# Joined sums in a table by node, one program for routing, selection and feed-forward, and attention sums two tiles ahead

**Profile.** One profiled execution on the slowest core, in us unless ns is written; L12 is line 12 of the kernel. 1 busy time (PEld: TensorE's weight loads), 2 busy tenths in 40 slices (PEclk: granted clock), 3 DMA queues, 4 the chain that ended last, 5 costly groups with the idle time before them and its releaser, 6 DMA issues. The chain is left out here.

```text
span 7251.2 us, 100598 instructions
## 1 busy us (share of the span) xinstructions
PE 4802.8 (66%) x24188; PEld 3540.5 (49%) x24188; DVE 4502.6 (62%) x11156; ACT 1854.9 (26%) x4757; POOL 3610.0 (50%) x2957
## 2 busy tenths in 40 slices
PE   4646666663147667664249768868888888871398
PEld 2435655563146556563138633345555555541256
DVE  5457777773257777774543346656666666656784
ACT  0212222321012222231112112223333333330122
POOL 0368888883778888884300020055555555525200
PEclk8856666665556666665569888878888888885698
DMA  6134444441134444441100010056666666643101
GB/s 208 33 87 102 104 108 103 106 107 28 35 89 108 100 109 104 101 109 22 24 0 0 12 36 0 0 133 158 152 160 151 158 153 157 160 107 86 36 0 42
DMA packets 983338, 632.53 MB, mean 87 GB/s; under 512 B 758396, under 2 KB 893636, under 8 KB 983249
## 3 DMA queue, kind: packets, MB, share of 16 engines
q1 hardware_dynamic: 461461, 251.57, 14.3%
q0 software_dynamic: 208768, 184.76, 12.0%
q10 hardware_dynamic: 313020, 195.24, 10.1%
HBM read 408.11 MB, written 219.99 MB: 87 GB/s over the span
## 5 line engine op out<-in xcount | busy, mean ns | idle before, releaser
L947 POOL DMA_INDIRECT e_gt<-tl,srcT x1600 | 2015.8, 1260 | 498.3 <-issue 482.6
L1236 POOL DMA_INDIRECT e_gt<-th,srcT x800 | 975.3, 1219 | 716.6 <-PE e_po L1380 496.5
L1073 PE MATMUL e_pa<-e_er,e_same 125*125 125x64 f32 x3200 | 513.4, 330 | 111.6 <-DVE e_same L989 111.6
L1073 PEld LDWEIGHTS e_pa<-e_er,e_same 125*125 125x125 f32 x3200 | 512.7, 250 | 132.7 <-DVE e_same L989 112.5
L1098 PE MATMUL e_po<-e_vals,e_same 125*125 125x68 f32 x3200 | 536.6, 331 | 0.0
L1380 PE MATMUL e_po<-e_gt,e_same 125*125 125x264 f32 x1600 | 513.3, 454 | 13.9 <-ACT e_out L1417 4.9
L609 POOL DMA_INDIRECT edge_rows<-tb_own,tb_slot x100 | 121.0, 1210 | 805.5 <-DVE tb_own L521 490.2
L1098 PEld LDWEIGHTS e_po<-e_vals,e_same 125*125 125x125 f32 x3200 | 506.7, 244 | 23.9 <-issue 1.2
L1141 ACT ACTIVATE e_out<-e_po 125x272 f32<-125x272 f32 x400 | 157.5, 394 | 1073.7 <-PE e_po L1098 1064.6
L989 DVE TENSOR_SCALAR e_same<-e_dstb,dstT 125x125 f32<-125x125 int32 x1600 | 387.2, 350 | 16.8 <-DMA e_er<-edge_rows 14.8
L1417 ACT ACTIVATE e_out<-e_po 125x264 f32<-125x264 f32 x800 | 308.8, 389 | 343.1 <-PE e_po L1380 325.6
(11 more groups left out here) (567 smaller groups left out, 10747.6 us busy)
## 6 DMA issues: line engine op xcount, KB each, us to landing
e_dstb<-in_dst_dram SPq DMA_DIRECT2D x300, 437.5 KB
pieces<-e_out ACTq DMA_DIRECT2D x100, 952.0 KB
pieces<-e_out ACTq DMA_DIRECT2D x200, 252.0 KB
e_er<-edge_rows SPq DMA_DIRECT2D x200, 224.0 KB
e_gt<-tl,srcT POOLq DMA_INDIRECT x1600, 3.0
edge_rows<-zero ACTq DMA_DIRECT2D x25, 1000.0 KB, 21.1
e_dstb<-in_dst_dram SPq DMA_DIRECT2D x300, 50.8 KB
e_gt<-th,srcT POOLq DMA_INDIRECT x800, 5.1
```

The lines of the kernel that those rows point to most:

```text
L947: pool.indirect_dma_start(out=gt[k % GB][:, c, :], out_offset=None, in_=table, in_offset=bass.IndirectOffsetOnAxis(ap=m.srcT[:, k * CB + c ...
L1073: mm = pe.matmul(ps_a[:, c * rw:(c + 1) * rw], same[x.g][:, c, :], er[x.b][:, c, :], start=True, stop=True)
L1236: pool.indirect_dma_start(out=gt[k % GB][:, c, :], out_offset=None, in_=table, in_offset=bass.IndirectOffsetOnAxis(ap=m.srcT[:, k * CB + c ...
```

**Old kernel.**

| | before |
|---|---|
| time, median of 3 (lowest to highest) | 7259.27 us (7257.77 to 7286.09) |
| profiled execution, its own time / span | 7253.78 us / 7251.2 us |
| TensorE busy | 4802.8 us (66%) |
| VectorE busy | 4502.6 us (62%) |
| GpSimd busy | 3610.0 us (50%) |
| ScalarE busy | 1854.9 us (26%) |
| granted TensorE clock, mean | 0.738 |

**Computes.**

```python
# layer 0: two GATv2 layers (4 heads x 16), a mixer, then the routed feed-forward
denom = segment_sum(ex, dst)                               # sums over the edges of a node
out = segment_sum((ex / denom[dst])[:, :, None] * xl[src], dst)
...
weights = einsum('bsd,do->bso', x, wr) + br                # routed feed-forward
k = max(1, int(0.5 * s)); kk = k - 1
sel_idx = top_k(weights, k)[1][:, :kk]
y = gelu(x[sel] @ w1 + b1) @ w2 + b2                       # 256 -> 1024 -> 256
processed = zeros_like(x).at[sel_idx].set(y * weights[sel])
...
# layer 1: one GAT layer (8 heads x 32) with self loops, and a linear attention
kv_mod = einsum('bhni,bhnj,bhne->bhije', kn, kn, vN)       # attention sums over all nodes
kv = einsum('bhnd,bhne->bhde', kn, vN)
```

**Modification.** Joined sums: `rest0` and `rest1` get one row per node, filled with zeros in the setup; the join scatters its rows to the first node of a run (`rest_i`), and the node stage fetches them as plain blocks on SyncE. The index copies on GpSimd go, its loop is unrolled, and the scatter of trip i follows the gathers of trip i+1. Routing, selection and feed-forward are one program: TensorE does transposes and the counts of the search beside the products, all products are kept (`y_all`), and VectorE applies weights after the search. The attention sums make transposes two tiles ahead, in the same turn as the values.

```diff
@@ setup
-    m.rest0 = m.dram("rest0", (NC, W0 + 2 * H0))
-    m.rest1 = m.dram("rest1", (NC, W1 + 2 * H1))
+    m.rest0 = m.dram("rest0", (N, W0 + 2 * H0))
+    m.rest1 = m.dram("rest1", (N, W1 + 2 * H1))
...
+            for to, n, w in ((m.rest0, 2, 1800), (m.rest1, 8, 1700)):
+                to = to.rearrange("r w -> (r w)").rearrange("(p n) -> p n", p=P)
+                for j in range(n):
+                    spray(act, to[:, j * w:(j + 1) * w], zero[0:P, 0:w], m.s_zrest)
...
+            ch.link(dve.tensor_copy(m.rest_i[:], dfc[:]))
@@ join_chunks
-            sp.wait_ge(s_ev, 1 + CK)
-            sp.dma_start(rest.rearrange("(k p) w -> p k w", p=CP), bt[:]).then_inc(s_o, 16)
+            for k in range(CK):
+                pool.wait_ge(s_ev, k + 2)
+                pool.indirect_dma_start(out=rest, in_=bt[:, k, :], in_offset=None,
+                                        out_offset=bass.IndirectOffsetOnAxis(ap=m.rest_i[:, k:k + 1], axis=0),
+                                        bounds_check=limit, oob_is_err=False).then_inc(s_o, 16)
@@ node_groups
-                        pool.indirect_dma_start(out=more[b][:, j, :], out_offset=None, in_=rest,
-                                                in_offset=bass.IndirectOffsetOnAxis(ap=idx[b][:, 1, j:j + 1], axis=0)
-                                                ).then_inc(s_g[b], 16)
+            for i in range(trips + 1):
+                for b in range(2):
+                    if i < trips:
+                        gather(2 * i + b)
+                for b in range(2):
+                    if i > 0 and slots is not None:
+                        scatter(2 * i - 2 + b)
...
+                    sp.wait_ge(S["pc"], free(q))
+                    spray(sp, more[b], view(rest)[q], s_r[b])
@@ route_weights, select_rows, feed_forward -> routed_feed_forward
+            def beside(s):
+
+                if s + LEAD < NT:
+                    turned(s + LEAD)
+                n, rest = divmod(s - NT, EVERY)
+                if rest == 0 and 0 <= n < BITS + 2:
+                    total(n + 1)
...
+            def hidden(g):
+                pe.wait_ge(s_xT, ready(2 * g + 1))
+                for j in range(HB):
+                    if HB * g + j >= 2:
+                        pe.wait_ge(s_g, HB * g + j - 1)
+                    for k in range(2):
+                        mm = pe.matmul(ps_h[j % 2][:, 0:G], w1[:, k, j * 128:(j + 1) * 128],
+                                       xT_all[:, k, g * G:(g + 1) * G], start=(k == 0), stop=(k == 1))
+                    mm.then_inc(s_h, 1)
+                    beside(2 * HB * g + j)
+
+            def product(g):
+                pe.wait_ge(s_ev, free(g))
+                pe.wait_ge(s_g, HB * (g + 1))
+                for x in range(2):
+                    for j in range(HB):
+                        mm = pe.matmul(ps_y[g % 2][:, x, :], hT[g % 2][:, j, x * P:(x + 1) * P], w2[:, j, :],
+                                       start=(j == 0), stop=(j == HB - 1))
+                        if j % 2:
+                            beside(2 * HB * (g + 1) + HB + (HB * x + j) // 2)
+                mm.then_inc(s_y, 1)
...
+            for g in range(pairs):
+                if g + 1 < pairs:
+                    hidden(g + 1)
+                product(g)
...
+                act.wait_ge(s_y, ready(g))
+                act.activation(y_all[:, 2 * g:2 * g + 2, :], ps_y[g % 2][:], ACT.Copy).then_inc(s_ev, 1)
...
+                dve.wait_ge(s_ev, ready(g))
+                y = y_all[:, ts, :]
+                ch.link(dve.tensor_tensor(y, y, b2[:].unsqueeze(1).to_broadcast([P, 2, D]), ALU.add))
+                ch.link(dve.tensor_tensor(y, y, wide(wts), ALU.mult))
+                ch.link(dve.tensor_tensor(m.X[:, ts, :], m.X[:, ts, :], y, ALU.add))
@@ attention_sums: VectorE, ScalarE, TensorE
-                if not isinstance(t, int) or t + 4 < NT:
-                    normed(t + 4, b)
+                if not isinstance(t, int) or t + 3 < NT:
+                    normed(t + 3, 1 - b)
...
-                if not isinstance(t, int) or t + 3 < NT:
-                    rows_T(t + 3, 1 - b)
+                if not isinstance(t, int) or t + 2 < NT:
+                    rows_T(t + 2, b)
...
                 if not isinstance(t, int) or t + 2 < NT:
+                    keys(t + 2, b)
                     values(t + 2, b)
-                if not isinstance(t, int) or t + 3 < NT:
-                    keys(t + 3, 1 - b)
                 sums(t, b)
```

More of the change, by code:

```diff
@@ L167, in setup @@
     m.slot_i = m.sb("slot_i", [P, NT], I32)
-    m.next_i = m.sb("next_i", [P, NT], I32)
+    m.rest_i = m.sb("rest_i", [CP, CK], I32)
     m.has = m.sb("has", [P, NT])
@@ L215, in setup @@
         jf = sb("jf", [P, NT])
+        next_i = sb("next_i", [P, NT], I32)
         last = sb("last", [1, 1], I32)
@@ L225, in setup @@
         ownc = sb("ownc", [CP, CK])
+        dfp_i, pvp_i = sb("dfp_i", [CP, CK], I32), sb("pvp_i", [CP, CK], I32)
+        dfp, pvp, first = sb("dfp", [CP, CK]), sb("pvp", [CP, CK]), sb("first", [CP, CK])
         zero = sb("zero", [128, 2000])
@@ L246, in _ @@
                              ).then_inc(s_ldc, 16)
+                for to, row, back in ((dfp_i, 0, 1), (pvp_i, P - 1, 2)):
+                    sp.dma_start(to[:, 1:CK], a["dstT"][row, CP - back:NC - back].rearrange("(k p) -> p k", p=CP)
+                                 ).then_inc(s_ldc, 16)
+                    sp.dma_start(to[back:CP, 0:1], a["dstT"][row, 0:CP - back].rearrange("(p a) -> p a", a=1)
+                                 ).then_inc(s_ldc, 16)
             sp.dma_start(dfr_i[:], bcast(a["dstT"][0], CP)).then_inc(s_ldc, 16)
@@ L292, in _ @@
             dve.memset(pvc_i[:], -1)
+            dve.memset(dfp_i[:], -2)
+            dve.memset(pvp_i[:], -1)
             ch.link(dve.memset(rn_i[:], 2 * N))
@@ L345, in _ @@
             ch.link(dve.tensor_scalar(tmp[:], es[:], 1.0 / P, 0.5 / P - 0.5, ALU.mult, ALU.add))
-            ch.link(dve.tensor_copy(m.next_i[:], tmp[:]))
-            ch.link(dve.tensor_copy(jf[:], m.next_i[:]))
+            ch.link(dve.tensor_copy(next_i[:], tmp[:]))
+            ch.link(dve.tensor_copy(jf[:], next_i[:]))
             ch.link(dve.tensor_scalar(jf[:], jf[:], 1.0, None, ALU.add))
@@ L365, in _ @@
                 ch.link(dve.tensor_tensor(seg[:], dd[:], oo[:], ALU.subtract))
+            ch.step(dve.tensor_copy(dfc[:], m.df_i[:]))
+            ch.step(dve.tensor_copy(dfp[:], dfp_i[:]))
+            ch.link(dve.tensor_copy(pvp[:], pvp_i[:]))
+            ch.step(dve.tensor_tensor(pvp[:], dfp[:], pvp[:], ALU.is_equal))
+            ch.link(dve.tensor_tensor(dfp[:], dfp[:], dfc[:], ALU.is_equal))
+            ch.link(dve.tensor_tensor(dfp[:], dfp[:], pvp[:], ALU.mult))
+            ch.link(dve.tensor_tensor(first[:], pvc[:], dfp[:], ALU.is_gt))
+            ch.link(dve.scalar_tensor_tensor(dfc[:], dfc[:], -2.0 * N, first[:], ALU.add, ALU.mult))
+            ch.link(dve.tensor_scalar(dfc[:], dfc[:], 2.0 * N, None, ALU.add))
+            ch.link(dve.tensor_copy(m.rest_i[:], dfc[:]))
         @block.tensor
@@ L613, in _ @@
                 pool.wait_ge(s_sc[b], 16 * NT // 2)
+            pool.wait_ge(m.s_zrest, 320)
 @phase
@@ L1445, in join_chunks @@
     vw, pw = width + heads, width + 2 * heads
-    s_ld, s_t, s_mr, s_mx, s_b, s_dd, s_ex, s_fp, s_m2, s_mm, s_ev, s_o = (
-        m.sem(f"{tag}_{n}") for n in ("ld", "t", "mr", "mx", "b", "dd", "ex", "fp", "m2", "mm", "ev", "o"))
+    s_ld, s_t, s_mr, s_mx, s_b, s_dd, s_ex, s_fp, s_m2, s_mm, s_ev = (
+        m.sem(f"{tag}_{n}") for n in ("ld", "t", "mr", "mx", "b", "dd", "ex", "fp", "m2", "mm", "ev"))
+    s_o = m.gather_sem(f"{tag}_o")
     c_dve = m.sem(f"{tag}_dve")
@@ L1467, in _ @@
             sp.dma_start(fp[:], pieces.rearrange("(k p e) w -> p k e w", k=CK, p=CP)[:, :, 0, :]).then_inc(s_ld, 16)
-            sp.wait_ge(s_ev, 1 + CK)
-            sp.dma_start(rest.rearrange("(k p) w -> p k w", p=CP), bt[:]).then_inc(s_o, 16)
-            sp.wait_ge(s_o, 16)
+        @block.gpsimd
+        def _(pool):
+            limit = pool.to_reg(N - 1)
+            for k in range(CK):
[3 more added lines that the diff above has]
+                                        bounds_check=limit, oob_is_err=False).then_inc(s_o, 16)
+            pool.wait_ge(s_o, 16 * CK)
         @block.tensor
@@ L1487, in _ @@
                 if k >= 2:
-                    pe.wait_ge(s_ev, k - 1)
+                    pe.wait_ge(s_ev, k)
                 for kk in range(CK):
@@ L1524, in _ @@
             dve.tensor_tensor(fp[:, :, width:vw], fp[:, :, width:vw], dd[:], ALU.mult).then_inc(s_fp, 1)
+            dve.tensor_copy(bt[:, :, vw:pw], fm[:]).then_inc(s_ev, 1)
             for k in range(CK):
@@ L1527, in _ @@
                 dve.tensor_copy(bt[:, k, 0:vw], ps_m[k % 2][0:CP, 0:vw]).then_inc(s_ev, 1)
-            dve.tensor_copy(bt[:, :, vw:pw], fm[:]).then_inc(s_ev, 1)
 TG = 5
@@ L1545, in node_groups @@
     trips = NT // TG // 2
```

(235 more changed lines are left out.)

72 lines of the change are left out of this document (3 added, 69 removed).

**Effect.** The edit saved 4.0% of the run time.

The changed kernel took 6975.51 us (median of four, 6954.57 to 6980.49) against 7258.52 us; the ratio to the kernel before is 0.9599, with a 95% interval of 0.9582 to 0.9616, so 283 us or 4.0% faster, where 222 us were forecast. The profiled executions have spans of 7251.2 us before and 6952.9 us after, 298 us apart.

The account below looks back on a forecast made before the run. Limits were taken by place: GpSimd's indirect transfers in the first node stage, VectorE in the routing pass, TensorE's products in the feed-forward. Terms: 75 + 60 + 8 + 95 - 16 = 222 us off, giving 7,037 us, range 6,975 to 7,110.

Parts of the forecast that it names:

- Gathers in the first node stage: Layer feeding the second edge pass: 50 gathers of joined sums leave GpSimd's queue, which stays the limit; 75 us off.
- The second node stage: Next such layer: with half the gathers gone, VectorE's own work covers all but the first; about 60 us off.
- The third: Third call, wide rows, VectorE nearly full: 8 us off, estimated from five gathers fewer ahead of its first group.
- Feed-forward: Feed-forward stage with routing and selection joined to TensorE's 359 us of products: together 95 us off.
- the hidden search: Feed-forward: selection hides behind the products except some 12 us of its matmuls; 70 us off.
- the overlapped routing: Routing pass, paced by VectorE at an estimated 80 us: TensorE fills it with some 34 us of products; 25 us off.
- a cold clock: Routing pass: takes back a part of the some 34 us of products there, leaving 25 us off.
- Attention sums: Transposes and values of one tile within a turn should mostly fill TensorE's 83.7 us wait for features; 5 us on.
- Setup: Zeros for the tables by node, 8.6 MB, and more index work in the setup: 8 us on.
- joins: Scatters in place of a store in the three joins: 3 us on.

**Why the gain was larger than forecast.**

The main cause of the measured outcome is GpSimd's queue of indirect transfers. The change takes 50 of the 150 transfers of the first node stage off it, and 50 of 100 in each of the others. With these gathers alone put back, and all else as changed, the kernel took 7089.7 us, so they carry 114 of the 283 us; the first node stage went back from 151.7 to 228.6 us and the second from 132.4 to 177.8 us. The joined feed-forward program carries as much, 114.5 us by the two traces; no run undid the whole of it.

The forecast had these two causes and was too small: it gave 222 us, and the two profiled executions lie 298 us apart. Of the 76 us that it missed, the attention sums make 37, the gaps with index copies in the first node stage 19 and the feed-forward 19.5.

Point by point:

- **Gathers in the first node stage, forecast 75 us off: 96 us.** The term for the gathers was right: with them alone put back the stage took 76.9 us more. The step that failed is that the loop's other cost was put at nothing: 19 us for index copies on GpSimd and the gaps around them. They could be read in the trace of the kernel before. In its timeline of GpSimd (start, length, instruction, idle time before it) two copies stand between blocks of transfers, and the first transfer behind them comes after 1.05 us in place of 0.30:

```profile
1846.37 1.19 POOL L1616 DMA_INDIRECT edge_rows<-n_own,n_idx  x1 [0.30 <-issue]
1847.56 0.20 POOL L1595 COPY n_idx<-start_i 125x5 int32 x1
1847.69 0.19 POOL L1595 COPY n_idx<-next_i 125x5 int32 x1
1848.93 1.23 POOL L1600 DMA_INDIRECT n_first<-pieces,n_idx  x1 [1.05 <-issue]
1850.46 1.21 POOL L1603 DMA_INDIRECT n_more<-rest,n_idx  x1 [0.30 <-issue]
```

  From the end of the last transfer to the start of the next is 1.37 us, 1.07 more than the usual gap. The stage has 19 such gaps between its blocks, and together they are 18.7 us longer than the usual ones. With the second gather put back into the new loop none is left, and the stage was 19.2 us shorter than before; in the second node stage nine such gaps add 9.3 us, and there that run was 9.0 us shorter than before.

- **The second node stage, forecast 60 us off: 54 us.** The forecast took VectorE's own work to cover all gathers but the first. That is how it came out for the transfers: VectorE waits for them ahead of its first two groups alone, 17.7 us where it was 77.1. The pace is not set by its work alone, though: it is busy 74 of 132 us and waits 23.3 us for ScalarE. The third, forecast 8: 3.5 us. VectorE was busy 176 of 216 us there, and its wait for the first group only fell from 27.6 to 22.4 us.

- **Feed-forward, forecast 95 us off (70 for the hidden search, 25 for the overlapped routing): 114.5 us.** With the routing pass ahead of all products and the search beside them the stage took 430.9 us. So the search, hidden behind the products, gives 81.4 us and the overlap of the routing 33.1. Both terms were sized too small. The forecast left 12 us of the search's matmuls in the open; products and search together took 354.4 us in that run, 4 more than the program of the products in the kernel before (350.5 us), and a count takes 208 ns beside the products where it took 344. The products beside the routing pass were put at 34 us, of which a cold clock was to take back 9. It took back some 2: 160 of the 1600 product matmuls run in the pass, at 0.217 us each (347.8 us for 1600 in the kernel before) they are worth 35 us, and 33.1 were gained. With them the granted clock of the pass is 0.85, without them 0.50, and the pass became no longer (77 us to its last transpose either way).

- **Attention sums, forecast 5 us slower: 32 us faster.** This is the step that failed outright. The forecast took TensorE's wait for the features as slack that the moved transposes would fill. They filled little of it: the waits add up to 83.7 us before, and to 39.0 for the features and 37.8 for the copy of the transposes after. And it did not ask at which clock TensorE works behind such a wait. A turn, one tile's pass through the loop, is a closed chain: VectorE makes the features (4.43 us), TensorE multiplies them, ScalarE squares the next values, VectorE starts on the next features. In the kernel before, TensorE's timeline around a wait reads:

```profile
4504.99 0.62 PE L2255 MATMUL as_pc<-as_feats,as_kc 125*128 125x132 f32 x4
4507.88 1.79 PE L2255 MATMUL as_pa<-as_feats,as_v 125*32 125x512 f32 x8 [2.26 <-DVE as_feats L2114]
4509.42 0.46 PE L2255 MATMUL as_pc<-as_feats,as_v 125*32 125x65 f32 x8
4509.64 1.95 PE L2255 MATMUL as_pa<-as_feats,as_v 125*32 125x512 f32 x8
4511.34 0.38 PE L2255 MATMUL as_pc<-as_feats,as_v 125*32 125x65 f32 x8
```

  And in the kernel after:

```profile
4251.49 1.07 PE L2258 MATMUL as_pa<-as_feats,as_v 125*32 125x512 f32 x8 [1.26 <-DVE as_feats L2119]
4252.38 0.30 PE L2258 MATMUL as_pc<-as_feats,as_v 125*32 125x65 f32 x8
4252.49 1.05 PE L2258 MATMUL as_pa<-as_feats,as_v 125*32 125x512 f32 x8
4253.35 0.30 PE L2258 MATMUL as_pc<-as_feats,as_v 125*32 125x65 f32 x8
```

  The same group of products takes 3.84 us in the first (4507.88 to 4511.72, granted clock 0.50) and 2.16 us in the second (granted clock 1.00). The half clock falls there on the link of the chain that everything waits for. It does not follow every long wait: in the kernel before, 37 of the 50 groups stand behind a wait of more than 2 us, and 16 of these take 2.16 us and 21 take longer. In the kernel after the wait is split in two, 0.8 us for the copy of the transposes and, but for the last tiles, at most 1.3 us for the features, and 42 of the 50 groups take 2.2 us or less, where it was 21. All 50 groups together take 138.1 us before and 112.2 us after, which is 26 of the 32 us.

  That it is the clock and not the order is shown by two runs: with the old order alone put back the stage took 448.7 us, and with the old order and two useless products of zeros ahead of the wait 419.1 us at a clock of 0.99, with every group at 2.16 us. In all four kernels the shortest turn apart from the last is 7.97 us; the mean turn, from one start of VectorE's features to the next, is 8.82 before, 8.61 with the old order back, 8.17 after and 8.01 with the useless products.

  The Trainium skill, Perfetto Trace Analysis, section Matmul Optimizations, states that the matmul engine scales its power with its utilization, and that matmuls should therefore run back to back. The trace agrees in part: the fullest engine, busy 386 of 420 us, had 0.99, but before and after the change TensorE was busy 80% of the stage (368 of 459 us and 342 of 427) and had 0.84 and 0.91.

- **Setup 8 us slower and joins 3 us slower**: +8.8 us for the setup, as forecast; the joins with what lies between them and the next stage came out 2 us shorter together, the first two some 0.5 and 0.3 us longer and the third 2.9 us shorter. Why the third gained was not tried.

What stays open: the 9.7 us between two runs of the same old order of the attention sums, which differ in where the slow stretches fall (the groups of products together take 138.1 and 131.8 us); what sets that, and why the clock falls in some turns and not in others, was not tried. Of the setup's 8.8 us, zeros and index work were not told apart. The 81.4 us of the search are a difference of two stages and include whatever else the joining of three programs saves.

**What to carry to other kernels.**

Where GpSimd issues indirect transfers back to back and sets the pace, count them with their gaps: taking 50 off was worth 76.9 us here, 1.5 us each, and two small copies in that queue cost not their 0.2 us each but a gap that was 1.07 us longer. In the third node stage, where VectorE is busy 178 of 213 us, 50 fewer gave 2 us. Before calling a wait of TensorE slack, look whether the matmuls behind it are on the chain and whether some of them take near double the time of others like them; here filling the wait, even with useless products, shortened the stage by 29.6 us. And when small matmuls are moved beside large ones, cost them at the clock that the large ones have: a count took 208 ns there and 344 ns alone.

**What the hardware showed beyond that.**

- A mean granted clock does not rank two runs of a stage: the old order of the attention sums took 448.7 us at 0.81 and 458.4 us at 0.84. The mean of the matmuls on the chain does (710 against 742 ns each).
- An indirect transfer of 125 rows costs GpSimd 1.22 us for rows of 72 floats and 1.54 us for the 272 floats of the third node stage (76.7 us for 50 in the changed kernel; 1.47 us each in the kernel before): a fifth to a quarter more for almost four times the bytes.
- The second block's edge pass, whose code is the same in all of them, took 1734 to 1760 us in the five traces of the changed kernel and its variants, so differences of some 20 us were read from the stages and not from the totals.
